# Up projections in pairs, four GELU buffers and a stacked bias product in an eight-expert transformer block

## The edit

- Order on TensorE: before, the up projection of each expert from 4 on stands ahead of the down projection of the expert before it (up 4, down 3, attention's output, up 5, down 4, up 6, transposes of the second norm, down 5, up 7, gate, channel mixing and down 6, down 7). After, it is as the diff's list has it. ScalarE and VectorE are reordered to match.
- `g` has four buffers instead of three; the split up weights share four buffers instead of having eight.
- The bias product (router weights by `b2`) was four fp32 matmuls of 8 rows by 128 columns. It becomes one matmul of 96 rows by 512 columns: the rows are three stacked parts of the 32 (tile, expert) weights, and the host lays out `b2` as a block diagonal, three times. GpSimd and ScalarE make the parts. The four transposes of the router weights become one.
- The router weight's split stands earlier on VectorE, the transposes of `zp_tok` one place earlier on TensorE, the split of up weight 3 later on VectorE, and the add of the bias after down projection 2.

```diff
-G_BUFS = 3
+G_BUFS = 4
+W1_BUFS = 4
...
-        b2_sb = sb("b2_sb", [EXP, CH])
+        b2_sb, b2_parts = sb("b2_sb", [3 * NT * EXP, TOK]), sb("b2_parts", [3 * NT * EXP, TOK], f32r)
...
@@ tensor
             turn(A[1], z_tok, range(NT)).then_inc(zmT_ps, 1)
-            up(0, range(3, HC))
             pe.wait_ge(norm_zp, 1)
             turn(A[2], zp_tok, range(NT)).then_inc(zpT_ps, 1)
+            up(0, range(3, HC))
             up(1)
...
-            for n in range(NT):
-                last = nc.tensor.transpose(tile(A[0], n)[0:EXP, :], w_tok[:, n, :], ident[:])
-            last.then_inc(wT_ps, 1)
+            nc.tensor.transpose(A[0][0:3 * NT * EXP, 0:P], w_thrice[:].rearrange("p o n e -> p (o n e)"), ident[:])\
+              .then_inc(wT_ps, 1)
             up(3)
...
-            for n in range(NT):
-                last = mm(tile(A[1], n), wT[:, n * P:(n + 1) * P], b2_sb[:], start=True, stop=True)
-            last.then_inc(b2_ps, 1)
+            mm(A[1][:], wT[:], b2_parts[:], start=True, stop=True).then_inc(b2_ps, 1)
...
-            for e in range(2, EXP):
-                if e == 4:
-                    attention_out()
-                if e > 2 and e + 1 < EXP:
-                    up(e + 1)
-                if e == 5:
-                    turn_h2()
-                if e != 6:
-                    down(e)
-                else:
...
+            down(2)
+            up(4)
+            up(5)
+            down(3)
+            attention_out()
+            down(4)
+            up(6)
+            up(7)
+            turn_h2()
+            down(5)
+            gate_in()
+            channel_in((0, 1))
+            down(6, (0, 1))
+            channel_in((2, 3))
+            down(6, (2, 3))
+            channel_out()
+            down(7)
@@ scalar
-            A_(wT[:], A[0][0:EXP, :], ACT.Copy).then_inc(wT_sb, 1)
+            A_(wT[:], A[0][0:3 * NT * EXP, 0:P], ACT.Copy).then_inc(wT_sb, 1)
+            A_(wT_full[2 * NT * EXP:], A[0][2 * NT * EXP:3 * NT * EXP, 0:P], ACT.Copy).then_inc(wT_sb, 1)
+            gelu(3)
+            round_w1(4)
+            round_w1(5)
+            gelu(4)
+            gelu(5)
+            round_w1(6)
+            round_w1(7)
...
@@ vector
             take_y(2)
-            split_w1(5)
+            dve.wait_ge(y_taken, NT * 3)
+            dve.wait_ge(b2_ps, 1)
+            V.tensor_tensor(flat(acc[:]), flat(acc[:]), A[1][:], ALU.add).then_inc(acc_ready, 1)
+            split_w1(6)
+            split_w1(7)
+            take_y(3)
...
@@ gpsimd
+            pool.wait_ge(b2_in, 16)
+            G.tensor_copy(b2_parts[:], b2_sb[:]).then_inc(b2_rounded, 1)
+            pool.wait_ge(b2_rounded, 1)
+            G.tensor_tensor(b2_parts[rest], b2_sb[rest], b2_parts[rest].bitcast(f32), ALU.subtract).then_inc(b2_split, 1)
...
+            pool.wait_ge(wT_sb, 2)
+            G.tensor_tensor(wT[third], wT_full[third], wT[third].bitcast(f32), ALU.subtract).then_inc(wT_split, 1)
```

More of the change, by code:

```diff
@@ L47, in build @@
         kvr_sb, mats_sb = sb("kvr_sb", [P, 3, P]), sb("mats_sb", [P, LATER])
-        b2_sb = sb("b2_sb", [EXP, CH])
+        b2_sb, b2_parts = sb("b2_sb", [3 * NT * EXP, TOK]), sb("b2_parts", [3 * NT * EXP, TOK], f32r)
         fk_hi, fk_lo = sb("fk_hi", [P, HID], f32r), sb("fk_lo", [P, HID], f32r)
         w_sb = sb("w_sb", [P, EXP, 2, HID])
-        w1_hi, w1_lo = sb("w1_hi", [P, EXP, HID], f32r), sb("w1_lo", [P, EXP, HID], f32r)
+        w1_hi, w1_lo = sb("w1_hi", [P, W1_BUFS, HID], f32r), sb("w1_lo", [P, W1_BUFS, HID], f32r)
         wr_parts = sb("wr_parts", [P, 2 * EXP], f32r)
@@ L80, in build @@
         m1, m2, f1, f2, gap, ed, dn, g1 = (sb(n, [P, NT]) for n in ("m1", "m2", "f1", "f2", "gap", "ed", "dn", "g1"))
-        share2, share, w_tok = (sb(n, [P, NT, EXP]) for n in ("share2", "share", "w_tok"))
-        wT = sb("wT", [EXP, TOK])
+        share2, share = sb("share2", [P, NT, EXP]), sb("share", [P, NT, EXP])
+        w_thrice = sb("w_thrice", [P, 3, NT, EXP])
+        w_tok = w_thrice[:, 0]
+        wT_full, wT = sb("wT_full", [3 * NT * EXP, P]), sb("wT", [3 * NT * EXP, P], f32r)
         x_hi, x_lo = sb("x_hi", [P, TOK], f32r), sb("x_lo", [P, TOK], f32r)
@@ L143, in build @@
         pre_sum, rw_ready, o_ps = sem("pre_sum"), sem("rw_ready"), sem("o_ps")
-        logit_ps, logit_sb, gap_ready, ed_ready, w_ready, wT_ps, wT_sb, b2_ps, acc_ready = (
-            sem(n) for n in ("logit_ps", "logit_sb", "gap_ready", "ed_ready", "w_ready", "wT_ps", "wT_sb", "b2_ps",
+        logit_ps, logit_sb, gap_ready, ed_ready, w_ready, wT_ps, wT_sb, wT_split, b2_rounded, b2_split, b2_ps, acc_ready = (
+            sem(n) for n in ("logit_ps", "logit_sb", "gap_ready", "ed_ready", "w_ready", "wT_ps", "wT_sb",
+                             "wT_split", "b2_rounded", "b2_split", "b2_ps",
                              "acc_ready"))
@@ L181, in _ @@
             sp.dma_start(w_sb[:, 1, 1, :], w12[1, 1]).then_inc(w2_in[1], 16)
-            sp.dma_start(b2_sb[:], b2).then_inc(b2_in, 16)
             sp.dma_start(w_sb[:, 2, 1, :], w12[2, 1]).then_inc(w2_in[2], 16)
@@ L186, in _ @@
                 sp.dma_start(w_sb[:, e, 1, :], w12[e, 1]).then_inc(w2_in[e], 16)
+                if e == 3:
+                    sp.dma_start(b2_sb[:], b2).then_inc(b2_in, 16)
                 if e == 4:
@@ L209, in up @@
                 pe.wait_ge(w1_split, e + 1)
+                b = e % W1_BUFS
                 for m in ms:
@@ L214, in up @@
                     cols = slice(m * P, (m + 1) * P)
-                    split_mm(H[i % 3][:], w1_hi[:, e, cols], w1_lo[:, e, cols], x_hi[:], x_lo[:]).then_inc(up_done, 1)
+                    split_mm(H[i % 3][:], w1_hi[:, b, cols], w1_lo[:, b, cols], x_hi[:], x_lo[:]).then_inc(up_done, 1)
             def down(e, tiles=range(NT)):
@@ L301, in _ @@
             pe.wait_ge(vx_ready, 2)
-            for n in range(NT):
-                last = nc.tensor.transpose(tile(A[0], n)[0:EXP, :], w_tok[:, n, :], ident[:])
-            last.then_inc(wT_ps, 1)
+            nc.tensor.transpose(A[0][0:3 * NT * EXP, 0:P], w_thrice[:].rearrange("p o n e -> p (o n e)"), ident[:])\
+              .then_inc(wT_ps, 1)
             up(3)
             pe.wait_ge(rt_ready, 2)
-            pe.wait_ge(wT_sb, 1)
-            pe.wait_ge(b2_in, 16)
-            for n in range(NT):
-                last = mm(tile(A[1], n), wT[:, n * P:(n + 1) * P], b2_sb[:], start=True, stop=True)
-            last.then_inc(b2_ps, 1)
+            pe.wait_ge(wT_sb, 2)
+            pe.wait_ge(wT_split, 1)
+            pe.wait_ge(b2_split, 1)
+            mm(A[1][:], wT[:], b2_parts[:], start=True, stop=True).then_inc(b2_ps, 1)
             def attention_out():
@@ L379, in round_w1 @@
                 act.wait_ge(w1_in[e], 16)
-                A_(w1_hi[:, e], w_sb[:, e, 0, :], ACT.Copy).then_inc(w1_rounded, 1)
+                A_(w1_hi[:, e % W1_BUFS], w_sb[:, e, 0, :], ACT.Copy).then_inc(w1_rounded, 1)
             def gelu(e, ms=range(HC)):
@@ L442, in _ @@
             act.wait_ge(wT_ps, 1)
-            A_(wT[:], A[0][0:EXP, :], ACT.Copy).then_inc(wT_sb, 1)
[L444 to L460, removed]
+            A_(wT[:], A[0][0:3 * NT * EXP, 0:P], ACT.Copy).then_inc(wT_sb, 1)
[7 more added lines that the diff above has]
+            round_w1(7)
+            act.wait_ge(mats_in, 16)
+            A_(fk_hi[:], mats_sb[:, FK_W:], ACT.Copy).then_inc(fk_rounded, 1)
+            gelu(6)
+            gelu(7)
+            act.wait_ge(h2T_ps, 1)
+            A_(h2_halo[:], A[2][:, P - 1:P], ACT.Identity, bias=vec(LN2_B), scale=vec(LN2_W))
+            A_(h2[:, 1:], A[1][:], ACT.Identity, bias=vec(LN2_B), scale=vec(LN2_W)).then_inc(h2_ready, 1)
+            act.wait_ge(fr_ps, 1)
+            A_(th[:], A[0][:], ACT.Tanh, scale=0.5).then_inc(th_ready, 1)
+            for j in range(HC):
+                act.wait_ge(fk_ps, j + 1)
+                A_(kk[:, j, :], A[1 + j % 2][:], ACT.Relu).then_inc(relu_done, 1)
         @block.vector
@@ L490, in split_w1 @@
                 dve.wait_ge(w1_rounded, e)
-                V.tensor_tensor(w1_lo[:, e], w_sb[:, e, 0, :], w1_hi[:, e].bitcast(f32), ALU.subtract)\
+                b = e % W1_BUFS
+                V.tensor_tensor(w1_lo[:, b], w_sb[:, e, 0, :], w1_hi[:, b].bitcast(f32), ALU.subtract)\
                  .then_inc(w1_split, 1)
@@ L507, in take_y @@
                 dve.wait_ge(down_done, NT * (e + 1))
-                if e == 2:
+                if e == 3:
                     dve.wait_ge(acc_ready, 1)
@@ L523, in _ @@
             neg = step(V.tensor_scalar(column(neg_mean[:]), mv[:, :, 0:1], -1.0, None, ALU.mult))
+            dve.wait_ge(small_in, 16)
+            V.tensor_copy(wr_parts[:, 0:EXP], small_sb[:, WR:WR + EXP]).then_inc(wr_rounded, 1)
+            dve.wait_ge(wr_rounded, 1)
+            V.tensor_tensor(wr_parts[:, EXP:], small_sb[:, WR:WR + EXP], wr_parts[:, 0:EXP].bitcast(f32), ALU.subtract)\
+             .then_inc(wr_split, 1)
             dve.wait_ge(roots_own, 1)
@@ L540, in _ @@
```

(31 more changed lines are left out.)

## What the kernel has to compute

```python
def _L0_attn_ref(x, ...):
    h = _ln(x, ln1_w, ln1_b); hx = _shift(h)
    xk, xv, xr = (h * m + hx * (1.0 - m) for m in (tmk, tmv, tmr))
    k, v = xk @ att_kw.T, xv @ att_vw.T
    rwkv = sigmoid(xr @ att_rw.T) * _wkv(time_decay, time_first, k, v)
    x = x + rwkv @ att_ow.T
    h = _ln(x, ln2_w, ln2_b); hx = _shift(h)
    xk, xr = (h * m + hx * (1.0 - m) for m in (f_tmk, f_tmr))
    kk = square(relu(xk @ f_kw.T))
    return x + sigmoid(xr @ f_rw.T) * (kk @ f_vw.T)

def _L0_ffn_ref(x, Wr, W1, b1, W2, b2):
    top_v, top_i = top_k(softmax(x @ Wr.T), 2)
    top_v = top_v / sum(top_v)
    for e in range(8):
        w_e = sum(where(top_i == e, top_v, 0.0))
        y = gelu(x @ W1[e].T + b1[e]) @ W2[e].T + b2[e]
        out = out + y * w_e
    return out
```

## The kernel as it stood

| | |
|---|---|
| median of 3 runs | 83.99 us (82.39, 83.99, 91.86) |
| profiled execution, its own time | 82.43 us |
| its span, slowest core | 80.6 us (cores 79.8 to 80.6) |
| granted TensorE clock | 1.0 on every core |
| TensorE busy | 75.1 us, 93% of the span |
| VectorE busy | 59.2 us, 74% |
| ScalarE busy | 44.4 us, 55% |
| GpSimd busy | 6.2 us, 8% |
| chain that ended last | TensorE 80%, VectorE 7%, DMA 5%, ScalarE 3% |

### Profiler output for the unedited kernel

How to read it: one execution, slowest core, us unless ns; L and a number is a source line. 1 busy time by engine, 2 the same in 40 slices (tenths; PEclk the granted TensorE clock), 3 DMA queues, 4 the chain that set the end, 5 groups by cost and what they waited for, 6 DMA issues and landing times.

```text
span 80.6 us, 1326 instructions; the slowest of 8 cores (79.8 to 80.6 us)
## 1 busy us (share of the span) xinstructions
PE 75.1 (93%) x476; PEld 61.8 (77%) x476; DVE 59.2 (74%) x162; ACT 44.4 (55%) x73; POOL 6.2 (8%) x25
## 2 busy tenths in 40 slices
PE   2977989989999999999999999999999999999980
PEld 1313667555998976879989988998998889999970
DVE  3068979996999929999999999684199934660940
ACT  4219992999965987990079109607923981500000
POOL 6230050000000700000000001400000000000000
DMA  1979799999700000000000000000000000000022
GB/s 25 255 169 300 268 310 312 311 316 258 262 8 0 0 0 0 0 0 0 0 4 8 0 0 0 0 0 0 8 0 0 0 0 0 0 0 8 0 69 65
DMA packets 3623, 5.96 MB, mean 74 GB/s; under 512 B 536, under 2 KB 1184, under 8 KB 3616
## 3 DMA queue, kind: packets, MB, share of 16 engines
q1 hardware_dynamic: 3472, 5.84, 25.2%
q10 hardware_dynamic: 144, 0.03, 0.3%
HBM read 5.60 MB, written 0.26 MB: 73 GB/s over the span
## 4 chain that ended last, share of the span: by engine, by line
PE 80%; DVE 7%; DMA 5%; ACT 3%; issue 1%; ACTq 0%
PE ps_y L228 33%; PE ps_h L199 8%; PE ps_h L201 8%; PE ps_h L200 7%; DMA x_tok<-x_own 5%; PE ps_a L352 4%; PE ps_a L228 2%; PE ps_a L205 2%; DVE xn_tok L528 1%; PE ps_a L310 1%; PE ps_a L199 1%; PE ps_a L200 1%; PE ps_a L201 1%; PE ps_a L319 1%; PE ps_a L333 1%
## 5 line engine op out<-in xcount | busy, mean ns | idle before, releaser
L390 ACT ACTIVATE g<-ps_h,small_sb 128x512 f32<-128x512 f32 x32 | 21.1, 690 | 14.5 <-PE ps_h L201 14.3
L228 PEld LDWEIGHTS ps_y<-w_sb,g 128*128 128x128 f32 x240 | 28.0, 192 | 1.0 <-issue 0.5
L228 PE MATMUL ps_y<-w_sb,g 128*128 128x128 f32 x240 | 28.4, 275 | 0.0
L199 PE MATMUL ps_h<-x_hi,w_hi 128*128 128x512 f32 x29 | 12.4, 429 | 0.3 <-ACT g L390 0.3
L201 PE MATMUL ps_h<-x_hi,w_lo 128*128 128x512 f32 x29 | 11.4, 394 | 0.0
L200 PE MATMUL ps_h<-x_lo,w_hi 128*128 128x512 f32 x29 | 11.4, 394 | 0.0
L491 DVE TENSOR_TENSOR w_lo<-w_sb,w_hi 128x512 fp32r<-128x512 f32 x7 | 4.8, 683 | 5.2 <-ACT w_hi L380 5.2
L514 DVE SCALAR_TENSOR_TENSOR acc<-ps_y,w_tok,acc 128x128 f32<-128x128 f32 x24 | 6.7, 343 | 0.8 <-PE ps_y L228 0.8
L234 PE MATMUL ps_h<-warm 128*128 128x512 bf16 x13 | 5.1, 525 | 2.4 <-DVE warm L517 1.5
L199 PEld LDWEIGHTS ps_h<-x_hi,w_hi 128*128 128x128 f32 x29 | 5.5, 189 | 2.2 <-ACT g L390 1.2
L201 PEld LDWEIGHTS ps_h<-x_hi,w_lo 128*128 128x128 f32 x29 | 5.4, 188 | 1.3
(11 more groups left out here) (174 smaller groups left out, 109.1 us busy)
## 6 DMA issues: line engine op xcount, KB each, us to landing
w_sb<-w SPq DMA_DIRECT2D x16, 256.0 KB, 7.7
mats_sb<-mats SPq DMA_DIRECT2D x1, 640.0 KB, 9.3
x_tok<-x_own SPq DMA_DIRECT2D x1, 256.0 KB, 3.7
xp_tok<-x_pre SPq DMA_DIRECT2D x1, 256.0 KB, 5.0
out<-out_sb SPq DMA_DIRECT2D x4, 64.0 KB, 1.7
kvr_sb<-kvr SPq DMA_DIRECT2D x1, 192.0 KB, 5.4
small_sb<-small ACTq DMA_DIRECT2D x1, 26.5 KB, 3.8
b_sb<-b SPq DMA_DIRECT2D x1, 4.0 KB
```

Of the source, the lines that this page charges most:

```text
L199: mm(dst, w_h, a_h, start=True, stop=False)
L228: last = mm(dst, g[:, e % G_BUFS, m, n * P:(n + 1) * P], w_sb[:, e, 1, m * P:(m + 1) * P], start=(m == 0), stop=(m == HC - 1))
L390: A_(g[:, e % G_BUFS, m, :], H[i % 3][:], ACT.Gelu, bias=vec(B1 + i)).then_inc(gelu_done, 1)
```

## Forecast, written ahead of the run

TensorE was taken to bound the kernel from about 17 us to the end. Savings of 0.22, 0.94 and 0.33 us (1.49) less 0.6 us of new waiting gave 0.9 us, 82.4 to 81.5 us, range 80.7 to 82.6 us.

## Measured

New time over old: 1.108, so slower.

| | before | changed |
|---|---|---|
| executions, us | 82.39, 82.45, 83.99, 91.14, 91.38, 91.86 | 90.41, 91.53, 91.72, 91.85, 91.85, 91.86 |
| median | 87.56 | 91.78 |
| ratio | | 1.108, 95% interval 1.094 to 1.122 |
| span of the profiled execution, slowest core | 80.6 us | 89.9 us |
| TensorE busy | 75.1 us | 84.3 us |

The executions fall into two kinds by the clock that TensorE was granted, and the ratio compares executions before near 82.4 us (the profiled one ran at full clock) with executions after in which every core ran at 0.81 of it; over all six executions after, it was 44 of 48 cores. Three of the six executions before took 91.1 to 91.9 us as well; the clocks of their cores are not on record. So the first question is whether the change makes that clock more frequent, and the second what it does where the clock stays whole.

A forecast was written before the change was run, and what follows sets the result against it.

The forecast's parts named there:

- the opening: Start of TensorE's stream: earlier router product and moved zp_tok transposes give nothing, the same GELU wait by 16.5 us.
- The transposes and the bias product: TensorE: four router-weight transposes become one, 0.22 us saved; eight bias-product instructions become one matmul, 0.94 us saved.
- The pairs, and the wait of up projection 5 for its split: TensorE: two down-to-up changes saved (0.08 us each) and a wait of about 0.17 us gone, 0.33 us.
- The new wait ahead of channel mixing: After the gate product: up projection 7 no longer hides VectorE's chain to xk2's split, about 0.6 us of new waiting.
- The forecast's own terms, 1.26 and 3.57 us: From down projection 5's start, h2 ready at 1.26 us; VectorE's chain from h2 to xk2's split takes 3.57 us.
- The other side as the prediction saw it: GpSimd's two splits end after TensorE reaches the bias product, channel wait longer: some 3 us together, 84.5 us; slower 0.05.

The follow-up runs named there:

- 3 of 8: Changed kernel with the old opening order, plus a TensorE wait for hp ahead of up projection 1, against the kernel before; median 83.85 us.
- the second comparison: Changed kernel run again with nothing edited, against the kernel before; median 91.14 us, ratio 1.009 in the four executions without cores at 0.81.

## Looking back

### Why the prediction was wrong

It forecast 81.5 us, a gain of 0.9 us within 2%, and the kernel took 91.78 us in the median of six executions, 1.108 (1.094 to 1.122) of the time before. **The step that failed is the opening, priced at nothing.** The prediction said that the transposes of `zp_tok`, moved ahead of up projection 0's last chunk, would only let TensorE wait, and that it would meet the same wait for GELU by 16.5 us. At an unchanged clock the move was indeed free: cores with neither of the two falls told below span 79.9 us in the median, and 80.0 us with the old order put back. But the waits for GELU nearly went, and TensorE's speed, which the sum took as fixed, did not stay. The main cause of the measured outcome is that this move makes a lasting fall of TensorE's clock to 0.81 far more frequent: with the order put back and all the rest of the change kept, none of 12 executions had a core at 0.81 and the kernel took 82.45 us, on the same chip where the changed kernel had such cores in 9 of 13. The opening costs in three ways.

*The lasting fall of the clock, about 8.4 us.* In the kernel before, up projection 1 pauses twice for GELU, by about 0.2 and 0.45 us beyond the usual 0.23 us from start to start (slowest core):

```profile
14.78 0.40 PE L201 MATMUL ps_h<-x_hi,w_lo 128*128 128x512 f32 x1
15.23 0.50 PE L199 MATMUL ps_h<-x_hi,w_hi 128*128 128x512 f32 x1
...
15.80 0.39 PE L201 MATMUL ps_h<-x_hi,w_lo 128*128 128x512 f32 x1
16.47 0.50 PE L199 MATMUL ps_h<-x_hi,w_hi 128*128 128x512 f32 x1 [0.29 <-ACT g L390]
```

With the last chunk of up projection 0 behind the transposes, the pauses shrink to one of 0.1 us and TensorE runs through into the first down projection; from some moment between 20.8 and 23.7 us on, the granted clock is 0.81 to the end. It is a matter of chance per execution, and the change raises the chance: in the first comparison 6 of 6 executions had cores at 0.81, where three of the six before took 91.1 to 91.9 us too, so that this comparison alone would not show it; in a second one 9 of 13 had, where the kernel before had none in 23. Cores with this fall alone span 88.35 us in the median and those at full clock 79.9 us.

That the lost pauses are what counts in the moved order is less firmly shown. With the idle time ahead of the transposes filled by six matmuls, 6 of 7 executions had cores at 0.81; with two pauses of 0.2 and 0.45 us put back into that kernel, none of 12. These two differ in the pauses alone, but they ran on different chips, and no kernel without the pauses ran on the second. In favour of it, every kernel whose trace shows the two pauses stayed clear (the kernel before in 51 executions, the one with the order put back in 12, this one in 12), and each of the four whose trace does not had executions that fell (9 of 13, 6 of 7, 3 of 7 and 3 of 8).

*The short fall, about 1.3 us on a core that has it.* The moved transposes wait 1.44 us for the normalized second half, a wait that the prediction named and took as free. Behind it 45 of 104 cores ran at 0.5, the level of 1.2 GHz, for a stretch (about 14 to 17.4 us on one traced core); with the wait filled by matmuls, none of 56 did. The two falls show no link: the stretch at 0.5 came on 12 of 30 cores at 0.81 and on 33 of the other 74. Each of the four executions of the second comparison that had no core at 0.81 had cores with this stretch, and took 83.3 to 83.5 us, above the forecast range of 80.7 to 82.6 us.

*A later second half, 0.35 us.* The router weight's split, which the change also moved to an earlier place, used to stand on VectorE between the variance and the split of up weight 1. With it gone, VectorE's split begins before GpSimd's power of the variances. In the kernel before, then in the kernel with the opening's order put back:

```profile
10.74 1.18 POOL L719 TENSOR_TENSOR rp<-varp,neg_half 128x5 f32<-128x5 f32 x1 [5.25 <-DVE varp L545]
...
10.88 0.68 DVE L491 TENSOR_TENSOR w_lo<-w_sb,w_hi 128x512 fp32r<-128x512 f32 x1
```

```profile
10.48 0.68 DVE L504 TENSOR_TENSOR w_lo<-w_sb,w_hi 128x512 fp32r<-128x512 f32 x1
...
10.65 1.56 POOL L734 TENSOR_TENSOR rp<-varp,neg_half 128x5 f32<-128x5 f32 x1 [5.27 <-DVE varp L562]
```

The power took 1.18 us on all eight cores before and 1.55 or 1.56 us after, and the first key product of the attention starts at 17.29 us instead of 16.94 (means of eight cores). The Trainium skill, page "SBUF — State Buffer", section "Who interferes with whom", says that a VectorE instruction with two inputs in SBUF contends with a GpSimd instruction that reads SBUF, and that the order of issue decides which of them is blocked. The trace agrees where the split started first: the power took 0.38 us longer. Before, where the power had started first, the split beside it was not held up (0.68 us both times), and there the measurement decides. No run isolates this cost.

The rest of the sum can be judged in the kernel with the order of the opening put back, where the clock is whole. TensorE's timeline there, then two lines of the kernel before (slowest cores):

```profile
32.03 0.27 PE L309 MATMUL ps_a<-ident,w_thrice 128*96 128x128 f32 x1
...
35.23 0.40 PE L318 MATMUL ps_a<-b_parts,wT 96*128 96x512 f32 x1
35.47 3.73 PE L235 MATMUL ps_y<-w_sb,g 128*128 128x128 f32 x32
...
58.45 0.71 PE L211 MATMUL ps_a<-ident,z_tok 128*128 128x128 f32 x5
...
62.57 1.06 PE L340 MATMUL ps_a<-mats_sb,xr 128*128 128x128 f32 x8
64.09 0.47 PE L205 MATMUL ps_a<-xk_hi,fk_hi 128*128 128x512 f32 x1 [0.46 <-DVE xk_lo L694]
```

```profile
56.68 0.71 PE L205 MATMUL ps_a<-ident,z_tok 128*128 128x128 f32 x5
...
64.41 0.48 PE L199 MATMUL ps_a<-xk_hi,fk_hi 128*128 128x512 f32 x1
```

- The transposes and the bias product: forecast 1.16 us saved. From the first transpose to down projection 2 it is 3.44 us, and was 4.39 us: 0.95 us. The single transpose, forecast to free 0.22 us, freed almost nothing: 0.31 us to the next matmul for 0.35 us. The bias product gave about its 0.94 us.
- The pairs, and the wait of up projection 5 for its split: forecast 0.33 us. From down projection 2 to the transposes of the second norm 22.98 us, against 20.55 us and one up projection of 2.88 us: 0.45 us.
- The new wait ahead of channel mixing: forecast 0.6 us. From these transposes to channel mixing 5.64 us, against 7.73 us less that up projection: 0.79 us lost. The wait is in the last row, released by VectorE's split of the channel mixing's input (`xk_lo`) as forecast; its chain and the restart behind it were 0.2 us longer. The forecast's own terms, 1.26 and 3.57 us, add up to 4.83 us and not to the 4.88 us that it used, which makes no difference that counts.
- Together 0.95 + 0.45 - 0.79 = 0.61 us where 0.9 us was forecast, of which the later second half takes 0.35 us. The 0.26 us left agree with the ratio of 0.996 (0.993 to 1.000) measured with the order put back.

The other side as the prediction saw it, GpSimd's splits coming too late for the bias product, did not occur in that kernel: the last ended at 34.39 us and the bias product began at 35.23 us.

### What to carry to other kernels

When TensorE's stream is full on all cores, small waits in it may not be pure loss: here an order that took out 0.55 us of pauses cost some 8 us through a lower clock in 15 of 19 executions. Count executions by granted clock before a ratio is read, and test a change in the order with the pauses put back alone, on the same chip. When an instruction is taken from between two waits of TensorE, look for what will fill the hole; here one chunk of 0.7 us had been covering half of it.

### What the runs showed of the hardware

- The 0.81 came to pairs of cores: 0 and 1, 2 and 3, 4 and 5, or 6 and 7 always fell together (56 pairs, and no core alone, in the changed kernel and the variants that had it), often with the other pair of the same die clear of it. The Trainium skill, page "TensorE: Matmul & The Clock Gate", Part 1, tells of a peak-current limit that takes a whole die to 13/16 of the clock and holds it while the load lasts. The level, 0.81, agrees, and so does that it holds to the end; the extent does not, and the measurement decides.
- How often it comes differs: 44 of 48 cores in the first comparison and 30 of 104 later, with the same kernel. Why pauses of half a microsecond should matter so much stays open, as does why the opening without the rest of the change fell in 3 of 7 executions and the changed kernel with its wait filled in 6 of 7.
- A VectorE product of 128x32, 0.16 us before, took 1.21 us beside GpSimd's subtraction for the bias, and ended with it; it lay off the path. In the kernel with the opening put back:

```profile
28.70 1.26 POOL L742 TENSOR_TENSOR b_parts<-b_sb,b_parts 32x512 fp32r<-32x512 f32 x1
...
28.80 1.21 DVE L625 TENSOR_TENSOR share<-pick,ed 128x32 f32<-128x32 f32 x1
```
